# A state-space layer stack on one core: a half-wise delta table with 8 KB rows, inverse roots and convolution kept in PSUM, and a quarter of the input products moved from GpSimd to VectorE

**Profiler page.** The page is one execution under the profiler, slowest core; times in us unless marked ns, Lnnn a source line. Parts: engine busy times, 40 slices in busy tenths (PEclk is TensorE's granted clock), DMA queues, the critical chain, the costliest instruction groups (busy, mean ns, idle before and its releaser), DMA issues.

```text
span 11655.9 us, 90013 instructions
## 1 busy us (share of the span) xinstructions
PE 7827.1 (67%) x29200; PEld 2857.3 (25%) x29328; DVE 7694.1 (66%) x8445; ACT 5196.7 (45%) x7939; POOL 7444.5 (64%) x3085
## 2 busy tenths in 40 slices
PE   5666666766666766666766666666667666667644
PEld 2222222222222222222222222222222222222211
DVE  2566666667666767666767666767667676667653
ACT  2444444544444544444444445444445444445432
POOL 0566666676666666667676666666666666666674
PEclk8788888888888888888888888888888888888866
DMA  2344444344434344344343443444443444343432
GB/s 54 86 94 99 97 100 98 92 96 99 95 95 101 91 101 94 92 96 100 88 103 92 99 98 92 96 98 96 99 99 92 97 98 94 92 102 93 101 88 57
DMA packets 660998, 1094.25 MB, mean 94 GB/s; under 512 B 70744, under 2 KB 205584, under 8 KB 660496
## 3 DMA queue, kind: packets, MB, share of 16 engines
q1 hardware_dynamic: 660528, 1088.50, 39.3%
HBM read 909.53 MB, written 178.78 MB: 93 GB/s over the span
## 4 chain that ended last, share of the span: by engine, by line
issue 42%; POOL 24%; PE 11%; DMA 10%; ACT 6%; DVE 5%; SPq 2%; POOLq 0%; ACTq 0%; DVEq 0%
POOL state L1331 14%; POOL state L1343 10%; DMA crow<-bc_rows 7%; PE mb L650 4%; DVE state L1125 3%; DMA qk_parts<-parts 2%; PE hb L650 1%; PE yb L672 1%; ACT dk L913 1%; PE hb L837 1%; ACT prob L1061 1%; PE hb L852 1%; SPq L632 1%; SPq L630 1%; DVE parts L1258 1%
## 5 line engine op out<-in xcount | busy, mean ns | idle before, releaser
L1343 POOL TENSOR_TENSOR state<-urep,brow 128x1024 f32<-128x1024 f32 x1536 | 3782.0, 2462 | 3404.9 <-DMA urep<-delta_input 2105.4
L1125 DVE TENSOR_TENSOR_SCAN state<-dk,state 128x512 f32<-128x512 f32 x3072 | 3607.1, 1208 | 1349.1 <-POOL state L1343 768.9
L1331 POOL TENSOR_TENSOR state<-state,crow 128x1024 f32<-128x1024 f32 x1536 | 3764.5, 2451 | 751.3 <-DVE state L1125 641.3
L913 ACT ACTIVATE dk<-drep,aneg 128x511 f32<-128x511 f32 x3072 | 2072.9, 687 | 3200.5 <-DVE state L1125 2990.6
L672 PE MATMUL yb<-state,sum 128*32 128x512 f32 x6144 | 989.5, 722 | 1401.6 <-POOL state L1331 1401.2
L650 PE MATMUL mb<-xn,win 128*128 128x512 f32 x1536 | 963.2, 759 | 364.7 <-ACT delta_pad L937 147.1
L1258 DVE TENSOR_REDUCE parts<-hb 128x1 f32<-128x128 f32 (+3 forms) x2048 | 846.4, 481 | 522.6 <-PE hb L818 522.5
L816 PE MATMUL hb<-kst,qst 96*128 96x128 bf16 (+3 forms) x2048 | 608.3, 362 | 559.3 <-DMA kst<-qk_parts 484.1
L1061 ACT ACTIVATE prob<-hb 128x512 f32<-128x512 f32 (+1 forms) x1408 | 724.1, 560 | 275.4 <-PE hb L839 269.9
L650 PE MATMUL mb<-xc,wxd 128*128 128x512 f32 (+1 forms) x1152 | 643.3, 687 | 284.4 <-ACT xc L955 145.5
L837 PE MATMUL hb<-qst,kst 128*128 128x384 bf16 (+3 forms) x1920 | 535.3, 330 | 232.7 <-ACT prob L1061 221.6
(11 more groups left out here) (157 smaller groups left out, 10611.3 us busy)
## 6 DMA issues: line engine op xcount, KB each, us to landing
brow<-bc_rows SPq DMA_DIRECT2D x768, 256.0 KB
drep<-delta_input SPq DMA_DIRECT2D x768, 256.0 KB, 7.6
urep<-delta_input SPq DMA_DIRECT2D x768, 256.0 KB, 7.6
crow<-bc_rows SPq DMA_DIRECT2D x768, 256.0 KB
qst<-qk_parts SPq DMA_DIRECT2D x192, 256.0 KB, 9.2
delta_input<-mA SPq DMA_DIRECT2D x96, 512.0 KB, 2.9
delta_input<-delta_pad SPq DMA_DIRECT2D x96, 512.0 KB, 8.7
qk_parts<-parts SPq DMA_DIRECT2D x32, 1152.0 KB, 8.6
```

Source lines behind the costliest of these rows:

```text
L913: act.activation(dk[:, half, 1:T], drep[bh][:, b + half, 1:T], ACT.Exp, scale=aneg[:, l, g, k:k + 1]).then_inc(u_decay, 1)
L1125: dve.tensor_tensor_scan(v, dk[:, half, :], v, 0.0, ALU.mult, ALU.add).then_inc(u_scanned, 1)
L1331: pool.tensor_tensor(v[:], v[:], over_halves(crow[c % 2][:]), ALU.mult).then_inc(u_weighed, 1)
L1343: pool.tensor_tensor(state[u % NR][:], urep[bh][:, b:b + 2, :], over_halves(brow[c % 2][:]), ALU.mult).then_inc(u_driven, 1)
```

**Old kernel.**

| | before |
|---|---|
| median of 3 runs | 11650.13 us (11634.4 to 11651.28) |
| profiled execution | 11657.69 us |
| its span | 11655.9 us |
| TensorE busy | 7827.1 us (67%) |
| VectorE busy | 7694.1 us (66%) |
| ScalarE busy | 5196.7 us (45%) |
| GpSimd busy | 7444.5 us (64%) |
| transfers, mean of 16 engines | q1: 39.3% of the span |
| chain that ended last | issue 42%, GpSimd 24%, TensorE 11%, DMA 10%, ScalarE 6%, VectorE 5% |

**Reference program.**

```python
def mamba_block(x, nw, win, cw, cb, wx, a_log, dskip, wout):
    xn = rmsnorm(x, nw)
    xz = xn @ win
    xb, z = xz[..., :D], xz[..., D:]
    xc = silu(dwconv(xb, cw, cb))            # 4 taps along time
    proj = xc @ wx
    delta = softplus(proj[..., :D])
    Bi, Ci = proj[..., D:D + N], proj[..., D + N:]   # N = 16
    # per step: h = exp(delta * A) * h + delta * Bi * xc ;  y = sum_N(h * Ci) + dskip * xc
    return x + (y * silu(z)) @ wout
```

**Patch.**

- `u_drive` leaves units 4, 7, 12 and 15 of every phase to VectorE, which makes the same product just ahead of its scan of the unit.
- Delta and its product are made, written to DRAM and spread by halves of 128 features. The DRAM table now has one row of 4 x 512 values (8 KB) for each partition, and one transfer with a broadcast fills a whole `drep` or `urep` buffer, where four transfers with rows of 2 KB did.
- Delta now lies in the padded tile and its product in `mA` (they were the other way round); the rectifier of softplus is folded into the VectorE sum.
- Inverse roots, the convolution's sum, and the rests of the three-way bf16 split stay in PSUM tiles, where SBUF tiles held them. The convolution's first tap and the diagonal of the skip term go from VectorE to ScalarE.
- The gated product overwrites `sz`, where it was written to `mA`.
- All tables of places are new, and `UNITS` sets the units' places anew.

```diff
-        du_dram = nc.dram_tensor("delta_input", [2, 2, D, T], F32).ap()
+        du_dram = nc.dram_tensor("delta_input", [2, 2, HF, Q, 4 * T], F32).ap()
...
+        OWN = (4, 7, 12, 15)
+
+        def made(u, own):
+
+            e, n = divmod(u, NS)
+            k = e * len(OWN) + sum(1 for j in OWN if j < n)
+            return k if own else u - k
...
-        UNITS = {"b": -11, "drive": 10, "decay": -3, "scan": -2, "c": -7, "weigh": 14, "sum": 3}
+        UNITS = {"b": -12, "drive": -1, "decay": -5, "scan": -4, "c": -7, "weigh": 3, "sum": 0}
...
-        DURING = [("sp", 8, "spread", 1)]
+        DURING = [("sp", 1, "spread", 0, 1), ("sp", 4, "spread", 1, 1)]
...
-                 ("act", 19, "split", 1), ("pe", 20, "dl", 1), ("act", 20, "soft"), ("sp", 20, "put", 0),
-                 ("dve", 21, "step"), ("sp", 21, "put", 1), ("sp", 21, "spread", 0), ("dve", 21, "drive")]
...
+                 ("dve", 15, "conv", 1), ("pe", 16, "rows"), ("act", 16, "row"), ("pe", 17, "dl", 0),
+                 ("sp", 17, "put", 1, 0), ("act", 18, "soft", 0), ("sp", 18, "spread", 0, 0),
+                 ("dve", 19, "step", 0), ("sp", 19, "spread", 1, 0), ("pe", 20, "dl", 1),
+                 ("dve", 20, "drive", 0), ("act", 20, "soft", 1), ("sp", 20, "put", 0, 1),
+                 ("sp", 22, "put", 1, 1), ("dve", 23, "step", 1), ("dve", 25, "drive", 1), ("act", 30, "diag")]
...
-                for j in range(4):
-                    sp.dma_start(drep[bh][j * Q:(j + 1) * Q], du_dram[e % 2, 0, bh * P:(bh + 1) * P, :].rearrange(
-                        "(b p) t -> p b t", p=Q)).then_inc(d_in[bh], 16)
...
+            def m_spread(i, l, k, h):
+                e = RANK[i, l]
+                sp.wait_ge((d_out, u_out)[k][h], 16 * (e + 1))
                 if e > 0:
...
+                    last = NS * (e - 1) + 8 * (h + 1)
+                    if k == 0:
+                        sp.wait_ge(u_decay, HF * last)
+                    else:
+                        sp.wait_ge(u_driven, made(last, False))
+                        if made(last, True):
+                            sp.wait_ge(u_made, made(last, True))
+                sp.dma_start((drep, urep)[k][h][:].rearrange("p b t -> p (b t)"),
+                             du_dram[e % 2, k, h].rearrange("d (o x) -> o d x", o=1).broadcast_to([4, Q, 4 * T])
+                             ).then_inc((d_in, u_in)[k][h], 16)
...
             def u_scan(e, l, n, u, half):
-                if half == 0:
-                    dve.wait_ge(u_driven, u + 1)
+                if half == 0 and n in OWN:
+                    bh, g, b = tiles_of(n)
+                    c = u // 2
+                    if u >= NR:
+                        dve.wait_ge(u_summed, 2 * ((u - NR) // 2 + 1))
+                    dve.wait_ge(b_in[c % 2], 16 * (c // 2 + 1))
+                    dve.tensor_tensor(state[u % NR][:], urep[bh][:, b:b + 2, :], over_halves(brow[c % 2][:]), ALU.mult
+                                      ).then_inc(u_made, 1)
+                    dve.wait_ge(u_made, made(u + 1, True))
+                elif half == 0:
+                    dve.wait_ge(u_driven, made(u + 1, False))
                 dve.wait_ge(u_decay, HF * u + half + 1)
...
             def m_conv_(i, l, h):
                 e = RANK[i, l]
                 dve.wait_ge(m_xbp, HF * e + h + 1)
-                pad = delta_pad
-                last = dve.tensor_scalar(mA[:, h, :], pad[:, h, 0:T], cw[:, l, h, 0:1], cb[:, l, h:h + 1],
-                                         ALU.mult, ALU.add)
+                dve.wait_ge(m_tap, HF * e + h + 1)
                 for k in range(1, KC):
-                    link(last)
-                    last = dve.scalar_tensor_tensor(out=mA[:, h, :], in0=pad[:, h, k:k + T],
-                                                    scalar=cw[:, l, h, k:k + 1], in1=mA[:, h, :],
+                    if k > 1:
+                        link(last)
+                    last = dve.scalar_tensor_tensor(out=mb[:], in0=delta_pad[:, h, k:k + T],
+                                                    scalar=cw[:, l, h, k:k + 1], in1=mb[:],
                                                     op0=ALU.mult, op1=ALU.add)
                 last.then_inc(m_conv, 1)
...
+            def m_step(i, l, h):
+                e = RANK[i, l]
+                dve.wait_ge(m_soft, HF * e + h + 1)
+                dve.scalar_tensor_tensor(out=delta[:, h, :], in0=mb[:], scalar=0.0, in1=mA[:, h, :],
+                                         op0=ALU.max, op1=ALU.add).then_inc(m_delta, 1)
...
             def u_drive(e, l, n, u, half):
-                if half:
+                if half or n in OWN:
                     return
                 bh, g, b = tiles_of(n)
                 c = u // 2
                 if n % 8 == 0:
-                    pool.wait_ge(u_in[bh], 64 * (e + 1))
+                    pool.wait_ge(u_in[bh], 16 * (e + 1))
```

More of the change, by code:

```diff
@@ L333, in layered_block_kernel @@
         m_diag = sem("m_diag")
-        d_out = sem("d_out")
-        u_out = sem("u_out")
+        d_out = [sem("d_out0"), sem("d_out1")]
+        u_out = [sem("u_out0"), sem("u_out1")]
+        m_tap = sem("m_tap")
         d_in = [sem("d_in0"), sem("d_in1")]
@@ L340, in layered_block_kernel @@
         u_driven = sem("u_driven")
+        u_made = sem("u_made")
         u_decay = sem("u_decay")
@@ L473, in layered_block_kernel @@
-        assert all(len(v) == len(HEAD) and list(v) == sorted(v) for v in PLACE.values())
[L476 to L481, removed]
-                 ("act", 19, "split", 1), ("pe", 20, "dl", 1), ("act", 20, "soft"), ("sp", 20, "put", 0),
-                 ("dve", 21, "step"), ("sp", 21, "put", 1), ("sp", 21, "spread", 0), ("dve", 21, "drive")]
@@ new lines, in layered_block_kernel @@
+            "act": [-14, -11, -11, -9, -9, -9, -9, -7, -4, -3, 0, 1, 1, 4, 8, 8, 9, 11, 12, 15, 17, 17, 17, 17,
+                    18, 19, 19, 19, 20, 21, 22, 22, 24, 25, 25, 25, 25, 27, 28, 28, 28, 29, 29, 30, 31, 31, 31,
+                    31, 33, 34, 35, 37, 38, 41, 43, 44, 45, 47, 49, 50, 50, 53, 54, 56, 56, 57, 57, 57, 60, 61,
+                    61, 61, 61, 64, 64, 64],
+            "dve": [-16, -12, -11, -8, -8, -8, -7, -4, -3, -2, 6, 6, 6, 9, 9, 9, 9, 9, 10, 13, 14, 14, 14, 15,
[7 rows of a table added]
+        assert all(len(v) == len(HEAD) and list(v) == sorted(v) for v in PLACE.values())
@@ new lines, in layered_block_kernel @@
+        CHAIN = [("dve", 0, "gated"), ("pe", 0, "out", 0), ("dve", 1, "added", 0), ("pe", 1, "out", 1), ("dve", 3, "added", 1)]
+        BEGIN = [("act", 3, "square"), ("pe", 3, "stat"), ("act", 5, "root"), ("dve", 6, "norm"), ("pe", 7, "xb", 0),
+                 ("pe", 9, "xb", 1), ("act", 9, "pad", 0), ("pe", 10, "z", 0), ("act", 10, "pad", 1),
+                 ("act", 11, "zcopy", 0), ("pe", 12, "z", 1), ("act", 13, "zcopy", 1), ("act", 13, "tap"),
+                 ("sp", 13, "keep"), ("dve", 14, "conv", 0), ("act", 14, "silus"), ("sp", 14, "put", 0, 0),
+                 ("dve", 15, "conv", 1), ("pe", 16, "rows"), ("act", 16, "row"), ("pe", 17, "dl", 0),
[3 more added lines that the diff above has]
+                 ("sp", 22, "put", 1, 1), ("dve", 23, "step", 1), ("dve", 25, "drive", 1), ("act", 30, "diag")]
@@ new lines, in layered_block_kernel @@
+        DURING = [("sp", 1, "spread", 0, 1), ("sp", 4, "spread", 1, 1)]
+        EXPERT = [("sp", 0, "x0"), ("pe", 2, "mean"), ("dve", 3, "x1"), ("pe", 3, "logits"), ("pe", 4, "var"),
+                  ("dve", 5, "centre"), ("act", 5, "square"), ("dve", 7, "pick"), ("pe", 7, "turn"),
+                  ("act", 8, "root"), ("dve", 8, "scale"), ("act", 9, "root2"), ("dve", 10, "norm"),
+                  ("act", 10, "turned"), ("pe", 10, "up", 0), ("pe", 10, "up", 1), ("pe", 10, "up", 2),
+                  ("pe", 10, "up", 3), ("act", 11, "gelus"), ("dve", 12, "masked"), ("sp", 14, "store"),
+                  ("pe", 15, "down"), ("dve", 18, "final"), ("pe", 18, "back"), ("act", 18, "fetch")]
@@ L560, in u_rows_b @@
                 if c >= 2:
-                    sp.wait_ge(u_driven, 2 * (c - 1))
+                    sp.wait_ge(u_driven, made(2 * (c - 1), False))
+                    if made(2 * (c - 1), True):
+                        sp.wait_ge(u_made, made(2 * (c - 1), True))
                 sp.dma_start(brow[c % 2][:], rows_of(e, 0, n)
@@ L572, in u_rows_c, with m_put @@
                              ).then_inc(c_in[c % 2], 16)
-            def m_put(i, l, k):
+            def m_put(i, l, k, h):
                 e = RANK[i, l]
[L576 to L580, removed]
+                sp.wait_ge((m_delta, m_inp)[k], HF * e + h + 1)
+                sp.dma_start(du_dram[e % 2, k, h].rearrange("d (b t) -> b d t", b=4), (delta, mA)[k][:, h, :]
+                             ).then_inc((d_out, u_out)[k][h], 16)
+            def m_spread(i, l, k, h):
                 e = RANK[i, l]
-                sp.wait_ge(d_out, 16 * (e + 1))
```

(174 more changed lines are left out.)

15 lines of the change are left out of this document (removed), and 22 rows, old and new, of the table PLACE.

**Effect.** The edit cost 10.2% of the run time.

| | before | after |
|---|---|---|
| median | 11645.35 us (4 runs, 11634.4 to 11651.28) | 12827.16 us (4 runs, 12817.74 to 12855.21) |
| ratio, 95% interval | | 1.102, 1.100 to 1.104 |
| span of the profiled execution | 11655.9 us | 12816.0 us |
| VectorE busy | 7694.1 us | 7359.6 us |
| GpSimd busy | 7444.5 us | 6476.7 us |

The change made the kernel 10.2% slower, although GpSimd and VectorE both do less.

The account below looks back on a forecast made before the run. GpSimd was taken to pace the kernel: 11,650 us less 945 (products) and 1,050 (table wait), plus 1,150 (650 VectorE products, 500 new waits), gave about 10,800 us, between 10,250 and 11,350 us.

Parts of the forecast that it names:

- Half of the wait for the table goes: GpSimd's wait for the product table, 2105.4 us in 192 waits: half was taken as gone, 1,050 us.
- The 2,105 us that I halved: GpSimd's whole wait for the product table before, 192 waits, about 11 us at each half of a phase.
- the strongest way to the other side: 384 VectorE products at 3.26 us all delay scans, table wait stays whole: about 11,950 us; chance of slower 0.08.
- the 2 to 3 us that I had taken: Time of each of 384 products added on VectorE, 770 to 1,150 us; two thirds on the path, 650 us.
- 945 us less work on GpSimd: 384 of 1,536 products at 2462 ns leave GpSimd, taken to be on the path: 945 us saved.
- 500 us for waits that a faster GpSimd meets anew: On GpSimd, which comes to its waits sooner: 500 us of waits added to the forecast time.

**Why the prediction was wrong.**

The change made the kernel slower, 12,827 us against 11,645, because the new spread (the transfer that copies the table of delta, or of its product, from DRAM into `drep` or `urep`) is laid out with its four copies as the outermost dimension. The stretches of the changed kernel with such a spread kept 25% of the 16 DMA engines busy, the worth of four, at 104 GB/s; with rows outermost the kernel before had 85% at 184 GB/s. Two runs show it from both sides. The changed kernel with its spreads alone cut into four transfers with the 32 rows outermost took 11,239 us, 1,588 us less than the changed kernel. The kernel before with its spreads alone turned to copies outermost, in the same count, bytes and row size, took 12,923 us, 1,304 us more than the 11,620 us of the kernel before that ran beside it.

Which transfers have a landing time (the last number, in us) in the page's list, before and then with the changed kernel's spreads cut into rows outermost:

```profile
brow<-bc_rows SPq DMA_DIRECT2D x768, 256.0 KB
drep<-delta_input SPq DMA_DIRECT2D x768, 256.0 KB, 7.6
...
delta_input<-mA SPq DMA_DIRECT2D x96, 512.0 KB, 2.9
```

```profile
drep<-delta_input SPq DMA_DIRECT2D x768, 256.0 KB, 6.8
...
delta_input<-mA SPq DMA_DIRECT2D x192, 256.0 KB
```

GpSimd's product waits for two inputs, the table (`urep`) and the rows of B (`brow`), and each wait is put down in the trace to what came last. Point by point:

- **Half of the wait for the table goes, 1,050 us, with one transfer in place of four as a help.** This is the step that failed. I had counted transfers and bytes; the layout in the added line, `broadcast_to([4, Q, 4 * T])`, was not costed at all. In the change as made the waits for the two inputs together rose from 2,492 to 4,922 us, by 2,430 us, where I had taken 1,050 off. A clue was in the page before: the rows of B, already laid out as `[4, Q, T]`, have no landing time in the list of transfers, and the spreads had one (7.6 us); after the change the spreads have none either, and with rows outermost they have one again (6.8 and 6.1 us). The store of the table, turned to four blocks outermost by the same change, lost its landing time too (2.9 and 8.7 us before) and has none with the spread repaired.
- **What was left of that step with the layout repaired.** The wait put down to the table fell to 361 us, but the wait for both inputs was 2,786 us, more than the 2,492 us before: what left the one row stood in the other. So no run shows that the halves and the earlier spreads alone shorten GpSimd's waiting. The 2,105 us that I halved also held 292 us ahead of the first unit, which no spread inside a phase can save: at each later half it was about 9.5 us, not 11.
- **As the strongest way to the other side, the products on VectorE delay its scans.** I named the wrong rival. With all products back on GpSimd the changed kernel took 12,840 us, against 12,827; with the spreads repaired it took 11,259 against 11,239. The products cost 692.8 us on VectorE, 1.80 us each, a little under the 2 to 3 us that I had taken, and they are no part of the loss.
- **945 us less work on GpSimd is 945 us off the path.** The work did go, 1,015 us less busy time. It was worth nothing that can be told from noise in the change as made, and 20 us, 0.2%, with the spread repaired. I had argued that GpSimd's busy and idle time add up to the span and no other engine's do. That holds of any engine: GpSimd has only two large operations, so that all its idle time stands in their two rows, while the others' is spread over many. A closed account shows no pacing. The chain of waits before had GpSimd at 24% and issue at 42%, which was the warning.
- **500 us for waits that a faster GpSimd meets anew.** Without the wait ahead of the first unit, the waits for the rows of B grew from 386 to 3,146 us in the change as made, by 2,760 us, and to 2,128 us, by 1,741 us, with the spread repaired. This term was the largest miss in size, and not for the reason given: in the change as made the trace shows the rows queued behind two 1 MB spreads, 21.8 us from issue to use.

With the spread repaired the kernel's 11,239 us lies inside the range that I gave, 10,250 to 11,350 us. That is luck: the 945 us brought 20, and the waits came out otherwise than in the sum.

So the rest of the change, the halves, the earlier spreads, PSUM and the new places, is worth about 3.3% together with the repaired spread (11,239 us, ratio 0.9671 with 0.9656 to 0.9685). Which of these parts brings that, and why the rows of B still cost 2,425 us there, was not separated. The trace shows two candidates in that run. The SyncE queue waits 1,602 us, in program order, for the rows of B and C to be computed, with other issues behind that wait, where it waited 179 us before. And the store of the table, with four blocks outermost, is 12% of the chain that ended last. No run took either away.

**What to carry to other kernels.**

Read a transfer's outermost dimension before its count or its row size: a broadcast that puts a few copies first can leave most of the DMA engines idle, and cutting it into transfers with the rows first was worth 1,588 us of 12,827 here. A falling DMA share at equal bytes is no relief when the rate falls with it: 26.9% at 85 GB/s was the slow kernel, 40.4% at 97 GB/s the fast one. And before work taken off an engine is counted as time, ask what sends it to wait; busy plus idle adds up to the span for every engine.

**What the runs showed of the hardware.**

Fewer transfers did not cost the issuing engine less. Behind the spreads with copies outermost, single issues of 256 KB transfers took 5.46 and 9.88 us, where 0.5 us is usual in the same trace. Added up over the timeline, the SyncE queue spent about 2,660 us issuing before and about 5,000 us after, with a quarter fewer transfers; with the rows outermost about 3,080 us, and in the kernel before with copies outermost, at the old count, about 5,670 us.

A busy DMA engine is not an engine at its best rate. Worked out from the stretches shown, a busy engine moved 104 / 4 = 26 GB/s with the copies outermost and 184 / (0.85 x 16) = 13.5 GB/s with the rows outermost, so 3.4 times the busy engines moved 1.8 times the bytes. What holds the second layout to that rate no run here shows.

TensorE was also granted a lower clock: a mean of 0.781 of full speed against 0.823 before, and 0.816 with the rows outermost. From 6062 to 6070 us of the changed kernel, where it was not busy at all after 8.86 busy us in the 20 us before, it had 0.50, the lower of its two levels (1.2 GHz).
